# A small vision-transformer layer with attention and experts: where probabilities are normalised, v's bias added and the partial sums merged

**Profile.** One profiled execution on the slowest core, in us unless ns is written; L12 is line 12 of the kernel. 1 busy time (PEld: TensorE's weight loads), 2 busy tenths in 40 slices (PEclk: granted clock), 3 DMA queues, 4 the chain that ended last, 5 costly groups with the idle time before them and its releaser, 6 DMA issues.

```text
span 65.1 us, 1334 instructions
## 1 busy us (share of the span) xinstructions
PE 61.2 (94%) x389; PEld 52.5 (81%) x389; DVE 49.8 (77%) x156; ACT 33.7 (52%) x114; POOL 27.7 (43%) x73
## 2 busy tenths in 40 slices
PE   5989999999998999999999999999999999999930
PEld 3648799999997999986778887898798887998920
DVE  0016799999679989999363888997969979989850
ACT  0613779388959498897677564595125031200000
POOL 4000033868029868805840477367483592000000
PEclk9999999999999999999999999999999999999999
DMA  0899999999800000000000000000000000024022
GB/s 0 157 421 403 334 402 397 349 379 419 349 33 0 0 0 0 5 5 0 10 0 0 0 0 0 0 0 5 0 0 0 10 0 0 0 71 147 11 81 81
DMA packets 3157, 6.62 MB, mean 102 GB/s; under 512 B 338, under 2 KB 1614, under 8 KB 3150
## 3 DMA queue, kind: packets, MB, share of 16 engines
q1 hardware_dynamic: 2718, 5.72, 24.8%
q10 hardware_dynamic: 432, 0.82, 3.5%
HBM read 5.91 MB, written 0.63 MB: 100 GB/s over the span
## 4 chain that ended last, share of the span: by engine, by line
PE 89%; DMA 6%; DVE 1%; issue 1%
PE bank L700 16%; PE bank L702 16%; PE bank L701 16%; DMA wl_raw<-w_and_x 6%; PE bank L721 5%; PE bank L803 4%; PE bank L746 4%; PE bank L744 3%; PE bank L832 3%; PE bank L747 3%; PE bank L827 2%; PE bank L839 2%; PE bank L813 2%; PE bank L769 2%; PE bank L787 2%; PE bank L821 1%
## 5 line engine op out<-in xcount | busy, mean ns | idle before, releaser
L700 PE MATMUL bank<-ew_hi,xn_hi 128*128 128x512 f32 (+5 forms) x52 | 19.2, 370 | 0.0
L702 PE MATMUL bank<-ew_hi,xn_lo 128*128 128x512 f32 (+5 forms) x52 | 17.8, 342 | 0.0
L701 PE MATMUL bank<-ew_lo,xn_hi 128*128 128x512 f32 (+5 forms) x52 | 17.8, 342 | 0.0
L680 DVE SCALAR_TENSOR_TENSOR acc<-bank,scaled,acc 128x256 f32<-128x256 f32 (+1 forms) x35 | 15.6, 477 | 1.5 <-ACT acc L540 0.7
L702 PEld LDWEIGHTS bank<-ew_hi,xn_lo 128*128 128x128 f32 (+1 forms) x52 | 9.5, 183 | 1.4
L700 PEld LDWEIGHTS bank<-ew_hi,xn_hi 128*128 128x128 f32 (+1 forms) x52 | 9.7, 186 | 1.1
L701 PEld LDWEIGHTS bank<-ew_lo,xn_hi 128*128 128x128 f32 (+1 forms) x52 | 9.6, 184 | 0.8
L412 POOL TENSOR_TENSOR rstd<-var_eps,minus_half 128x1 f32<-128x1 f32 (+1 forms) x10 | 6.2, 623 | 0.8
L410 POOL TENSOR_SCALAR var_eps<-moments 128x1 f32<-128x1 f32 (+1 forms) x10 | 3.2, 320 | 6.8 <-DVE moments L556 6.5
L446 ACT CAST ew_hi<-ew_raw 128x512 fp32r<-128x512 f32 (+2 forms) x10 | 5.3, 541 | 0.3 <-DMA ew_raw<-expert_w 0.3
L405 POOL TENSOR_TENSOR ew_lo<-ew_raw,ew_hi 128x256 fp32r<-128x256 f32 (+1 forms) x6 | 4.9, 831 | 0.0
(11 more groups left out here) (115 smaller groups left out, 151.0 us busy)
## 6 DMA issues: line engine op xcount, KB each, us to landing
ew_raw<-expert_w SPq DMA_DIRECT2D x3, 512.0 KB, 10.4
x_raw<-x_t SPq DMA_DIRECT2D x3, 384.0 KB, 7.9
wl_raw<-w_and_x ACTq DMA_DIRECT2D x1, 488.0 KB, 6.4
wl_raw<-w_and_x SPq DMA_DIRECT2D x1, 488.0 KB, 5.7
wqkv_raw<-wqkv_in SPq DMA_DIRECT2D x1, 384.0 KB, 7.6
out<-acc SPq DMA_DIRECT2D x3, 128.0 KB
late<-late_in SPq DMA_DIRECT2D x1, 317.0 KB, 8.2
ew_raw<-expert_w SPq DMA_DIRECT2D x1, 264.0 KB, 8.9
```

Of the source, the lines that this page charges most:

```text
L680: nc.vector.scalar_tensor_tensor(out=acc[0:n, chain, t, :], in0=bank_of("y", y)[0:n, at:at + D], scalar=scaled[0:n, t, e:e + 1], in1=befor ...
L700: nc.tensor.matmul(out_ap, stat_hi, mov_hi, start=start, stop=False)
L701: nc.tensor.matmul(out_ap, stat_hi, mov_lo, start=False, stop=False)
L702: return nc.tensor.matmul(out_ap, stat_lo, mov_hi, start=False, stop=stop)
```

**Starting point.**

| what | value |
|---|---|
| time, median of 3 runs | 66.55 us (66.54 to 66.62) |
| profiled execution: its time, its span | 66.86 us, 65.1 us |
| TensorE matmul busy | 61.2 us (94% of the span) |
| VectorE busy | 49.8 us (77%) |
| ScalarE busy | 33.7 us (52%) |
| Pool busy | 27.7 us (43%) |
| granted TensorE clock | 1.0 over the whole span |
| chain that ended last | TensorE 89%, DMA 6%, VectorE 1% |

**Reference program.**

```python
h = tokens @ W_lin.T + b_lin, class tokens ahead, position_embeddings added   # 16 x 38 x 256
x = layernorm(h)
Q, K, V = x @ Wq.T + bq, x @ Wk.T + bk, x @ Wv.T + bv                         # head of 128
attn = softmax(where(causal, Q @ K.T, -inf) * 128 ** -0.5)
h = h + (attn @ V) @ Wo.T + bo
x = layernorm(h)
g = softmax(x @ gate_w + gate_b)
w = g * (g >= 0.1);  w = w / where(sum(w) == 0, 1, sum(w))
h = h + sum over 8 experts e of  w[:, e] * (x @ expert_w[e] + expert_b[e])
```

**Modification.** ScalarE multiplies each group's probabilities by the inverse row sum before they are transposed (`scale_p`), and the residual sum becomes a plain addition. v's bias is added when the product of probabilities and v is copied out of PSUM, so the wide copy of the bias, its product with Wo and its sum with bo are gone. The product for v of tiles 2 to 4 now covers all 128 rows, and three transfers between SBUF rows move image 15's 14-row pieces of v to where the rest group reads them; the gathered copy of its input and the second product with Wv are gone. The merges of tiles 0 to 3 are done by Pool, that of tile 4 stays on VectorE. The lists of steps of all four engines and the table of banks are written anew.

```diff
 # TensorE's list, the stretch of the attention of tiles 2 to 4
-... scores.1 v.2 scores.2 v.3 v.4 turn2.0 qk.2 turnp.1 gated.0 gated.1 pv.1 expert.2 scores.3 scores.4
-project.1 scores.5 turnp.2 expert.3 turnp.3 expert.4 pv.2 v.5 turn2.1 turnp.4 pv.3 expert.5 turnp.5
-pv.4 gated.2 gated.3 pv.5 turnw.0 expert.12 project.2 project.3 expert.13 bias.0 project.4 expert.6 ...
+... v.2 turn1.4 v.3 scores.1 scores.2 v.4 turn2.0 qk.2 turnp.1 gated.0 gated.1 pv.1 expert.2 scores.3 scores.4 turnp.2
+project.1 scores.5 expert.3 expert.4 turnp.3 expert.5 turnp.4 turn2.1 turnp.5 pv.2 pv.3 pv.4 pv.5
+turnw.0 gated.2 gated.3 project.2 project.3 expert.12 bias.0 expert.13 expert.14 expert.6 ...
 # SyncE
+            for t in SHARED:
+                sp.wait_ge(v_ready, t + 1)
+                rows_to = slice(EXTRA * (t - SHARED[0]), EXTRA * (t - SHARED[0] + 1))
+                sp.dma_start(v[rows_to, REST, :], v[OWN:P, t, :]).then_inc(v_rest_in, 16)
 # Pool
+                elif stage == "merge":
+                    n = SLOTS_OF[i]
+                    pool.wait_ge(y_added[i], MERGE_AT[i])
+                    nc.gpsimd.tensor_tensor(acc[0:n, 0, i, :], acc[0:n, 0, i, :], acc[0:n, 1, i, :],
+                                            ALU.add).then_inc(merged, 1)
 # ScalarE
-                elif stage == "bv":
-                    act.wait_ge(turn_loaded, 16)
-                    nc.scalar.activation(bv_wide[:], ident, ACT.Identity, bias=biases[:, 2:3],
-                                         scale=0.0).then_inc(bv_ready, 1)
-                elif stage == "rest_x":
-                    act.wait_ge(xn1_t_ready, TILES)
-                    nc.scalar.copy(xn1_rest[:].rearrange("p c (t n) -> p c t n", n=EXTRA),
-                                   xn1_t[:, :, SHARED[0]:TILES, OWN:P]).then_inc(xn1_rest_ready, 1)
                 elif stage == "copy_v":
-                    n = GROUP_SLOTS[i]
+                    n = SLOTS_OF[i]
+                elif stage == "scale_p":
+                    n = GROUP_SLOTS[i]
+                    act.wait_ge(row_inv_ready, i + 1)
+                    nc.scalar.activation(probs[0:n, i, 0:n], probs[0:n, i, 0:n], ACT.Copy,
+                                         scale=row_inv[0:n, i:i + 1]).then_inc(probs_scaled, 1)
                 elif stage == "copy_o":
-                    nc.scalar.copy(of_group(o_t, i), src).then_inc(o_t_ready, 1)
+                    nc.scalar.activation(of_group(o_t, i), src, ACT.Identity,
+                                         bias=biases[:, 2:3]).then_inc(o_t_ready, 1)
 # VectorE
-                elif stage == "bo_all":
-                    dve.wait_ge(bvo_done, 1)
-                    nc.vector.tensor_tensor(bo_all[:], bank_of("bvo", 0)[:, 0:D], late_col("bo"),
-                                            ALU.add).then_inc(bo_ready, 1)
                 elif stage == "row_inv":
                     nc.vector.reciprocal(row_inv[0:n, i:i + 1], row_sum[0:n, i:i + 1]).then_inc(row_inv_ready, 1)
-                    if i == REST:
-                        dve.wait_ge(row_inv_ready, GROUPS)
-                        nc.vector.tensor_scalar(probs[0:n, i, 0:n], probs[0:n, i, 0:n], row_inv[0:n, i:i + 1], None,
-                                                ALU.mult).then_inc(rest_ready, 1)
                 elif stage == "add_o":
-                    nc.vector.scalar_tensor_tensor(out=h2[0:n, i, :], in0=bank_of("project", i)[0:n, 0:D],
-                                                   scalar=row_inv[0:n, i:i + 1], in1=hidden[0:n, i, :], op0=ALU.mult,
-                                                   op1=ALU.add).then_inc(h2_ready, 1)
+                    nc.vector.tensor_tensor(h2[0:n, i, :], bank_of("project", i)[0:n, 0:D], hidden[0:n, i, :],
+                                            ALU.add).then_inc(h2_ready, 1)
 # TensorE
-                elif stage == "bvo":
-                    pe.wait_ge(bv_ready, 1)
-                    pe.wait_ge(late_loaded, 16)
-                    nc.tensor.matmul(take_bank("bvo", 0)[:, 0:D], bv_wide[:], late_col("wo"), start=True,
-                                     stop=True).then_inc(bvo_done, 1)
                 elif stage == "v":
-                    n = GROUP_SLOTS[i]
-                        stat = xn1_rest[:, c, :] if i == REST else xn1_t[:, c, i, 0:n]
+                    n = SLOTS_OF[i]
                 elif stage == "turnp":
-                    if i == REST:
-                        pe.wait_ge(rest_ready, 1)
-                    else:
-                        pe.wait_ge(probs_ready, i + 1)
+                    pe.wait_ge(probs_scaled, i + 1)
                 elif stage == "pv":
-                    pe.wait_ge(v_ready, i + 1)
+                    if i == REST:
+                        pe.wait_ge(v_rest_in, 16 * len(SHARED))
+                    else:
+                        pe.wait_ge(v_ready, i + 1)
```

More of the change, by code:

```diff
@@ L89 @@
         "embed1_hi.0 embed1_lo.0 embed_raw.2 embed1_hi.1 embed_raw.3 embed1_lo.1 embed_add.0 embed1_hi.2 "
[11 rows of a table removed]
-    "scalar": (
[9 rows of a table removed]
-    "vector": (
[12 rows of a table removed]
[11 rows of a table added]
+    "scalar": (
[10 rows of a table added]
+    "vector": (
[11 rows of a table added]
     "gpsimd": (
-        "x1_lo.2 rstd1.0 rstd1.1 rstd1.2 x_lo.5 rstd1.3 ew_lo.1 rstd1.4 ew_lo.3 ew_lo.0 rstd2.0 ew_lo.4 "
-        "ew_lo.9 weights.0 rstd2.1 weights.1 rstd2.2 rstd2.3 rstd2.4 weights.2 weights.3 weights.4 ew_lo.15"),
+        "x1_lo.2 rstd1.0 rstd1.1 rstd1.2 x_lo.5 ew_lo.2 rstd1.3 ew_lo.1 rstd1.4 ew_lo.3 ew_lo.6 ew_lo.7 "
+        "rstd2.0 ew_lo.8 weights.0 rstd2.1 ew_lo.10 weights.1 rstd2.2 rstd2.3 merge.0 weights.2 rstd2.4 "
+        "weights.3 merge.1 weights.4 merge.2 merge.3"),
 }
 BANK_USE = (
[8 rows of a table removed]
[8 rows of a table added]
 )
@@ L194, in build @@
         eb = sb("eb", [P, D], F32R)
-        bv_wide = sb("bv_wide", [P, P])
-        bo_all = sb("bo_all", [P, D])
         hidden = sb("hidden", [P, TILES, D])
@@ L213, in build @@
         wqk_lo = sb("wqk_lo", [P, DC, 2, HEAD], F32R)
-        xn1_rest = sb("xn1_rest", [P, DC, REST_SLOTS])
         q_rest = sb("q_rest", [P, REST_SLOTS])
@@ L288, in build @@
         eb_hi_ready, eb_ready = sem("eb_hi_ready"), sem("eb_ready")
-        bv_ready, bvo_done, bo_ready = sem("bv_ready"), sem("bvo_done"), sem("bo_ready")
+        probs_scaled = sem("probs_scaled")
         pool_step = sem("pool_step")
@@ L298, in build @@
         xn1_turned, xn1_t_ready = sem("xn1_turned"), sem("xn1_t_ready")
-        xn1_rest_ready, q_rest_ready = sem("xn1_rest_ready"), sem("q_rest_ready")
+        v_rest_in, q_rest_ready = sem("v_rest_in"), sem("q_rest_ready")
         wqk_hi_ready, wqk_lo_ready = sem("wqk_hi_ready"), sem("wqk_lo_ready")
@@ L303, in build @@
         scores_done, scores_ready, probs_ready = sem("scores_done"), sem("scores_ready"), sem("probs_ready")
-        row_inv_ready, rest_ready = sem("row_inv_ready"), sem("rest_ready")
+        row_inv_ready = sem("row_inv_ready")
         probs_turned, probs_t_ready = sem("probs_turned"), sem("probs_t_ready")
@@ L315, in build @@
         y_added = [sem(f"y_added{t}") for t in range(TILES)]
-        merged = sem("merged")
+        merged, last_merged = sem("merged"), sem("last_merged")
         split_of = {"wl_hi": (wl_part, wl_raw, wl_hi), "x_hi": (x_part, x_raw, x_hi),
@@ L340, in build @@
                        "pv": (o_t_ready, 1), "project": (h2_ready, 1), "turn2": (xn2_lo_ready, 1),
-                       "turnw": (w_stack_t_ready, 1), "bias": (acc_ready, 1),
-                       "bvo": (bo_ready, 1)}
+                       "turnw": (w_stack_t_ready, 1), "bias": (acc_ready, 1)}
         block = ctx.enter_context(nc.Block())
@@ L599, in _ @@
                     if i == 0:
-                        dve.wait_ge(bo_ready, 1)
-                    nc.vector.tensor_tensor(hidden[0:n, i, :], bank_of("embed", i)[0:n, 0:D], bo_all[0:n, :],
+                        dve.wait_ge(late_loaded, 16)
+                    nc.vector.tensor_tensor(hidden[0:n, i, :], bank_of("embed", i)[0:n, 0:D], late_col("bo")[0:n, :],
                                             ALU.add).then_inc(hidden_ready, 1)
@@ L624, in _ @@
                     dve.wait_ge(projected, i + 1)
-                    dve.wait_ge(row_inv_ready, i + 1)
                     dve.wait_ge(hidden_ready, i + 1)
-                    nc.vector.scalar_tensor_tensor(out=h2[0:n, i, :], in0=bank_of("project", i)[0:n, 0:D],
-                                                   scalar=row_inv[0:n, i:i + 1], in1=hidden[0:n, i, :], op0=ALU.mult,
-                                                   op1=ALU.add).then_inc(h2_ready, 1)
+                    nc.vector.tensor_tensor(h2[0:n, i, :], bank_of("project", i)[0:n, 0:D], hidden[0:n, i, :],
+                                            ALU.add).then_inc(h2_ready, 1)
                 elif stage == "stats2":
@@ L656, in _ @@
```

(17 more changed lines are left out.)

**After the run.** Change in run time: -0.24%.

| | kernel before | changed kernel |
|---|---|---|
| median, 21 runs each, in turn on one chip | 66.64 us | 66.55 us |
| ratio, 95% interval | | 0.9976 (0.9966 to 0.9987) |
| span of the profiled execution | 65.1 us | 64.6 us |
| busy: TensorE, VectorE, ScalarE, Pool | 61.2, 49.8, 33.7, 27.7 us | 59.5, 47.5, 35.0, 30.8 us |

The change makes the kernel 0.24% faster, about 0.16 us (0.0024 x 66.6), where 0.7 us was forecast. The profiled execution of before took 66.86 us, that of the changed kernel 66.42 us; so the two spans, 0.5 us apart, overstate the gain.

The account below looks back on a forecast made before the run. TensorE was taken to bound the kernel where the change acts. From 66.55 us, 0.9 us was taken off for removed products and 0.2 us given back as short waits: 65.85 us, range 65.45 to 66.40.

Parts of the forecast that it names:

- the 0.9 us that left TensorE: Whole kernel: the sum's rounded term for two products taken off TensorE, put at 0.87 to 0.99 us removed.
- the sum's claim that nothing is added on TensorE: TensorE, whole kernel: two products leave and no work is added there, so the added term is nothing.
- the longer path from scores to probabilities: Attention groups: scalings lengthen each path from scores to transpose by 0.3 to 0.5 us, mostly hidden by expert products between.
- The removed products: TensorE: v's bias with the output projection, 0.43 us, and image 15's own product for v, 0.44 to 0.56 us, leave.
- The longer path to the transposed probabilities: Near the last probabilities and the projections: 0.2 us given back as short TensorE waits, where ScalarE's queue is densest.
- The size of ScalarE's work: ScalarE, attention: gains six scalings of probabilities at 0.27 us each, 1.6 us in all, and loses three smaller operations.
- The merges on Pool: Four merges go from VectorE (424 ns for 128 rows) to Pool (805 ns for a like-sized subtraction); counted as nothing.
- The three transfers for image 15: Small transfers issued early, well ahead of the product that needs them; expected not to be seen.
- The other side: Attention: TensorE waits at five groups for the longer path, 0.3 us each, giving 67.15 us; chance of slower 0.13.

**Why the forecast of 0.7 us came to 0.16 us.**

**The main cause.** The new list for ScalarE begins with a cast that waits for two transfers, where the old one began with a cast that waits for one. The first of the two waits was built as an instruction of its own, and the load of ScalarE's function table, which is built directly ahead of the first cast, came to stand behind it: it ran at 4.59 us, after the first weights had landed, and not at 2.12 us. TensorE stood 1.2 us at its first products with cast weights. With only those two casts exchanged back, the kernel took 65.75 us against 66.48 us of the kernel before (ratio 0.9891); with only a tiny wait-free copy added ahead of them it took 65.63 us (0.9852); with only the exchange put into the kernel before, that one became slower by a ratio of 1.0133. By the traces of the changed kernel with and without the late load, the loss is 0.85 us at the first transposes of the normalised input and 0.82 us at the last addition. So most of the 0.9 us that left TensorE was lost again at the start.

The Trainium skill, ScalarE: Activation LUTs, What ACT_TABLE_LOAD costs, puts the load at about 1283 ns, and its section Step-by-step: what each stage is for (Table-load gate) has it placed by the compiler right before the activation that needs a table set that is not active. The traces agree on both: 1.28 us, and the load directly ahead of the first cast.

**The step that failed** is the sum's claim that nothing is added on TensorE and that the only cost to look for lay near the last probabilities and the projections. It held no term for the start of the rewritten lists, which was so put at nothing without a reason; the runs put 0.8 us there. The forecast took the reordered lists as a way of hiding the longer path from scores to probabilities, and read the stages from 20 us on. It did not compare the starts of the lists. The first 7 us have no slack: TensorE waited there for weights, in the kernel before too (0.3 us), and it has no wait from there to 59 us, so a loss there reaches the end all but undiminished.

**The removed products** (v's bias with the output projection, and image 15's own product for v) were put at 0.87 to 0.99 us. About right: with two like products put back into the changed kernel with its first two casts exchanged back, it took 66.68 us in place of 65.75 us, 0.9 us more by the ratios (0.4 to 1.4 us between the ends of their intervals), and the two held 0.43 and 0.56 us of the chain that ended last.

**The longer path to the transposed probabilities**, and the densest part of ScalarE's queue, were given 0.2 us as short waits of TensorE. None came there: TensorE has no wait between 7 and 59 us in the changed kernel, and the 0.18 us that it stood idle in the attention stage before are gone. About as much was given back, but at the end, where the sum had no term; that the size fits is luck. These are the last product on TensorE and the last addition on VectorE in the kernel before:

```profile
62.16 0.28 PE L702 MATMUL bank<-ew_hi,xn_lo 128*128 128x256 f32 x1
62.48 0.48 DVE L680 SCALAR_TENSOR_TENSOR acc<-bank,scaled,acc 128x256 f32<-128x256 f32 x1 [0.22 <-PE bank L702]
```

In the changed kernel VectorE does its last nine additions back to back, and the chain that ended last runs through them from 59.5 us on, where before it ran through TensorE up to the last one:

```profile
58.13 4.38 DVE L680 SCALAR_TENSOR_TENSOR acc<-bank,scaled,acc 128x256 f32<-128x256 f32 x9
...
61.54 0.28 PE L702 MATMUL bank<-ew_hi,xn_lo 128*128 128x256 f32 x1
```

Its last addition starts at 62.03 us, 0.49 us after the start of the last product, where before it was 0.32 us. So TensorE ends 0.62 us earlier than before, the last addition 0.45 us, and 0.17 us is lost between them. No run tells whether the order of the last steps or the earlier end of TensorE does it. With the table loaded early, the gain on the kernel before is 0.7 us with the casts exchanged back and 1.0 us with the wait-free copy (0.0109 and 0.0148 of 66.5 us).

The size of ScalarE's work was underrated: a scaling of 114x114 probabilities takes 0.40 us and not the 0.27 us of a plain copy, and the copy of the attention output with the bias in it 0.36 us in place of 0.27 us. ScalarE was busy for 8.33 of the 9.00 us from 25 us on, and that still held up nothing on TensorE. These are the two groups in the changed kernel, by line and shape (busy us, mean ns of one, idle before):

```profile
L504 ACT ACTIVATE probs<-probs,row_inv 114x114 f32<-114x114 f32 x5 | 2.0, 398 | 0.0
...
L516 ACT ACTIVATE o_t<-bank,turn 128x114 f32<-128x114 f32 x5 | 1.6, 359 | 0.4 <-PE bank L818 0.2
```

**The merges on Pool** were counted as nothing. They take 0.74 us (128 rows) and 0.79 us (114 rows) on average there; VectorE's longest wait from 45 us on is one of 1.5 us for ScalarE's start of a sum, and TensorE has no idle time from 45 to 59 us. No run here moved the merges back alone, so what they are worth by themselves stays open.

**The three transfers for image 15** were expected not to be seen. They were not: SyncE issues them between 25.35 and 27.80 us, the product that reads them is the last of those that begin at 32.63 us, and TensorE waits for none of them.

**The other side**, that TensorE waits at five groups for the longer path, 0.3 us each, did not come: its waits in the changed kernel name no probabilities.

**What to carry to other kernels.**

When a diff rewrites the order of an engine's work, compare the two lists from their first entry, and above all what the first ScalarE operation waits for: the table load stands directly ahead of it and, where that operation has two waits, behind the first of them. A first operation on ScalarE that waits for nothing, or for one event, let the load run under the first transfers; here that was worth 0.8 us of 66.5 us. Where every later stage keeps the limiting engine full, a loss at the start and a gain in the middle add up at the end, so both have to be in the sum. And when the limiting engine gets shorter, look at what ends last: here VectorE's last additions kept 0.17 us of what TensorE had gained.

**What the runs showed of the hardware that was not expected.**

The table load of 1.28 us was built behind a separate wait instruction when the operation after it had two waits, and with no wait ahead of it when that operation had one or none; by that alone it moved from 2.12 to 4.59 us. ScalarE's scaling by a column of SBUF took 0.40 us for 114x114 elements from SBUF to SBUF, longer than its copy of 114x114 elements out of PSUM, which took 0.25 us in the same trace.

In the trace of the kernel before with the late load, the granted clock was 1.0 while TensorE stood idle for 1.2 us up to 6.8 us, and 0.50, the lower level of 1.2 GHz, from 7 to 10 us, when it was busy again; from 11 us on it was 1.0. The trace of the changed kernel has the same idle time, and its granted clock stayed at 1.0 from 6.7 to 13 us. So a hole in TensorE's work can be followed by a stretch at the lower clock and is not always; no run shows what decides it.
